# An adaptive FFN on one core: first loads of x in pieces, block 1's A by GpSimd gathers, third 2's weights held for B

## The chip, the cores and the metric

The kernel runs on one core of a Trainium2 chip. Its time is the device time in microseconds; of three runs of the kernel before, the median was 284.45. Inside the core, TensorE multiplies matrices, ScalarE and VectorE work on the results and on the inputs, GpSimd makes constants and issues gathers, and SyncE (SP) issues most of the plain transfers. All transfers run on the same 16 DMA engines.

## The reference

1024 tokens (32 sequences of 32 tokens, 512 features each) go through a gated FFN with adapters, and then through a second dense layer with masks:

```
gate = x Wg^T + 0.5 * Bg[l](Ag[l] x)      # l: one of 16 adapters, chosen per sequence; rank 16
up   = x Wu^T + 0.5 * Bu[l](Au[l] x)      # 1376 columns each
act  = silu(gate) * up
down = act Wd^T + 0.5 * Bd[l](Ad[l] act)  # back to 512
hits = softmax(down C^T / 0.1) > 0.01     # 64 centroids
out  = x + where(any hit of the token and any hit of the column's cluster, down W^T + bias, 0)
```

## The kernel before

The tokens are eight blocks of 128 (four sequences each), taken in four pairs. The 1376 gate and up columns are three thirds of 512, 512 and 352 columns. A step is one third of one pair: it multiplies both blocks of the pair with the gate and the up columns of the third into PSUM banks, adds the adapter's part (B), and then ScalarE's Silu and VectorE's product give the activations, which TensorE transposes at the start of the next step and ScalarE copies out of bank 7. After the twelve steps come the down projection and the dense layer, block by block.

All matrices are float32 and are multiplied as sums of two parts: ScalarE copies an operand to a rounded format (the high part, `split_hi`, L232), VectorE subtracts that from the operand (the low part, `split_lo`, L235), and TensorE does three products (high by high, high by low, low by high). So each operand passes ScalarE and VectorE, in program order, before TensorE may use all of it. `chunk` (L834) is three such matmuls, for one of the four slices of 128 features, one block and gate or up.

Each engine runs its own list of instructions in order, and semaphores tie the lists together. The order around the change is written out by hand in `first_steps` of ScalarE and VectorE, in `first_step` and `second_step` of TensorE, and in the heads of the lists of SP and GpSimd:

SP issues block 0's x, the weights of third 0 in eight pieces (gate or up by four slices, 256 KB each), block 1's x, block 0's four A matrices (after the indices have come), then third 1's four pieces of 512 KB (L267) and, once the third of these has landed, third 2's four of 352 KB. (The title counts the thirds from 1; the code from 0. Third 2 of the title is `load_w(1, c)`.)

GpSimd makes a lane count, a block of ones for the warm-up, and the constants: an identity and a mask (five instructions, `consts`). Then, once VectorE has the row numbers, it gathers B of step 0 (`b_gu[0]`, L356), waits for the third piece of the second third's weights, and gathers B of step 1.

ScalarE issues the two index loads, loads its function table, does a small warm activation that waits for `consts`, and goes through the splits; between them it issues block 1's four A matrices (`load_adapter`, L238 and L239).

TensorE does 42 small matmuls on the ones (`warm_up`), then the first step by pieces as they come. Near its end `adapters_in` (L819) multiplies x by A for both blocks; VectorE masks and splits the result, `adapters_T` (L828) transposes it, ScalarE copies it (`copy_tT`), and `add_lora` (L851) multiplies it by B. `second_step` then does the second third with transposes of the first step's activations (`transpose_act`, L811) after the second and the fourth slice of the gate part; the second group needs bank 7 to have been copied out by ScalarE, whose list has `split_b_hi` of the next B and two weight splits ahead of that copy.

Of the kernel before, what the change touches and what calls it, by code (L numbers as in the profile page):

```python
# [26 lines left out]
I32 = mybir.dt.int32  # L27
# [4 lines left out]
P = 128  # L32
# [22 lines left out]
SOFT = [(0, BLOCKS - 2), (BLOCKS - 2, BLOCKS - 1), (BLOCKS - 1, BLOCKS)]  # L55
WARM_UPS = 42
COUNTS = 0
# [5 lines left out]
def build(nc, xT, x_tok, idx, idx_rows, wgu, wdT, ffnT, a_gu, a_dn, b_gu, b_dn, bias, assign, out):  # L63
    ctx = ExitStack()

    def sb(name, shape, dt=F32):
        return ctx.enter_context(nc.sbuf_tensor(name, shape, dt))

    def sem(name):
        return ctx.enter_context(nc.semaphore(name))  # L70
# [25 lines left out]
    b_rows = sb("b_rows", [P, BLOCKS], I32)  # L96
    pair_rows = sb("pair_rows", [P, PAIRS], I32)
    row_max = sb("row_max", [P, BLOCKS])
    row_sum = sb("row_sum", [P, BLOCKS])
# [47 lines left out]
    ld_w = [[sem(f"ld_w{j}_{c}") for c in range(HC if j else 2 * HC)] for j in range(THIRDS)]  # L147
    ld_idx, ld_idx_rep = sem("ld_idx"), sem("ld_idx_rep")
    ld_wd = [sem(f"ld_wd{k}") for k in range(3)]
# [81 lines left out]
    def split_hi(eng, dst, src):  # L231
        return eng.activation(dst, src, ACT.Copy)  # L232

    def split_lo(eng, dst, src, hi):
        return eng.tensor_tensor(dst, src, hi.bitcast(F32), ALU.subtract)  # L235
# [14 lines left out]
    def _(sp):  # L250
        def load_x(i, u, n):
            sp.dma_start(x_raw[:, u, :, :], xT.rearrange("(c p) t -> p c t", p=P)[:, :, bass.ds(n * P, P)]).then_inc(ld_x[u], 16)
# [6 lines left out]
        def load_ad(q, n):  # L259
            sp.wait_ge(ld_idx, 16)  # L260
            for b in range(BPB):
                l = sp.value_load(idx_sb[0:1, bass.ds(n * BPB + b, 1)], min_val=0, max_val=LORAS - 1)
                sp.dma_start(ad_raw[q][:, b, :, :].rearrange("p k r -> p (k r)"),
                             a_dn[bass.ds(l, 1), :, :].rearrange("l p n -> (l p) n")).then_inc(ld_ad[q], 16)

        def load_w(j, c):
            sp.dma_start(w_staged(j, c), wgu[j][c * P:(c + 1) * P, :]).then_inc(ld_w[j][c], 16)  # L267


        load_x(0, 0, 0)  # L270
        load_w0(sp, 0, 0)
        load_w0(sp, 0, 1)
        load_x(0, 1, 1)
        for c in range(2, HC):
# [4 lines left out]
        for c in range(2, HC):  # L279
            load_w0(sp, 1, c)  # L280
        for c in range(HC):
            load_w(1, c)
# [48 lines left out]
    def _(pool):  # L331
        pool.iota(lane[:, :], pattern=[[0, 1]], base=0, channel_multiplier=1).then_inc(rows_step, 1)
        pool.memset(ones[:, :], 1.0).then_inc(ones_ready, 1)
        pool.memset(ident[:, :], 0.0).then_inc(consts, 1)
        pool.memset(own_batch[:, :, :, :], LORA_SCALE).then_inc(consts, 1)
# [7 lines left out]
        pool.affine_select(out=own_batch[:, :, :, :], in_=own_batch[:, :, :, :], compare_op=ALU.is_ge, fill=0.0,  # L343
                           base=SEQ - 1, pattern=[[0, 2], [SEQ, BPB], [0, 2 * RANK]], channel_multiplier=-1).then_inc(consts, 1)
        pool.wait_ge(rows_ready, 2)

# [33 lines left out]
    def _(act):  # L380
        def split_x_hi(i, v, first=False):
            act.wait_ge(ld_x[v], 16 * i + 16)
            if not first:
                act.wait_ge(x_used, 2 * i + v - 1)
            split_hi(act, x_split[:, v, 0, :], x_raw[:, v, :, :].rearrange("p c t -> p (c t)")).then_inc(x_hi, 1)

        def split_w_hi(j, c0=0, c1=None):
# [33 lines left out]
        def first_steps():  # L421
            split_x_hi(0, 0, first=True)
            split_w_hi(0, 0, 2)
            split_x_hi(0, 1, first=True)
            act.wait_ge(ld_idx, 16)
            for b in range(BPB):
                split_w_hi(0, 2 + b, 3 + b)
                load_adapter(act, 1, 1, b, ld_a[1])
            split_w_hi(0, 2 + BPB, 2 * HC)
            split_b_hi(0, 0, first=True)  # L430
            split_w_hi(1, 0, 1)
            copy_tT(0)
            split_w_hi(1, 1, HC)

# [87 lines left out]

        act.dma_start(idx_rep[:, :], idx_rows).then_inc(ld_idx_rep, 16)
        act.dma_start(idx_sb[0:1, :], idx.rearrange("(a n) -> a n", a=1)).then_inc(ld_idx, 16)
# [52 lines left out]
    def _(dve):  # L577
# [5 lines left out]
        def adapter_rows():  # L583
            dve.wait_ge(rows_step, 2)
            dve.wait_ge(ld_idx_rep, 16)
            for u in range(2):
                own = slice(u * RB, (u + 1) * RB)
                dve.scalar_tensor_tensor(pair_rows[own, :], idx_rep[own, u:BLOCKS:2], float(RANK),
                                         rank_row[own, :].to_broadcast([RB, PAIRS]), ALU.mult, ALU.add).then_inc(rows_ready, 1)
            dve.scalar_tensor_tensor(b_rows[:, :], idx_rep[:, :], float(RANK),  # L590
                                     rank_row[:, :].to_broadcast([P, BLOCKS]), ALU.mult, ALU.add).then_inc(rows_ready, 1)

        def split_x_lo(i, v):
# [38 lines left out]
        def first_steps():  # L632
            split_x_lo(0, 0)
            split_w_lo(0, 0, 2)
            split_x_lo(0, 1)
            adapter_rows()
            split_w_lo(0, 2, 2 * HC)
            dve.wait_ge(consts, 5)
            split_b_lo(0, 0)
            adapters_in(0)  # L640
            split_w_lo(1)
# [162 lines left out]
    def _(pe):  # L804
# [9 lines left out]
        def adapters_in(i):  # L814
            for v in range(2):
                pe.wait_ge(ld_x[v], 16 * i + 16)
                pe.wait_ge(ld_a[v], 16 * BPB * (i + 1))
                for c in range(HC):
                    last = pe.matmul(bank[6][:, v * P:(v + 1) * P], x_raw[:, v, c, :], a_raw[:, v, :, c, :],  # L819
                                     start=(c == 0), stop=(c == HC - 1))  # L820
            last.then_inc(t_done, 1)
# [38 lines left out]
        def first_step():  # L860
            pe.wait_ge(x_hi, 1)
            pe.wait_ge(w_hi, 1)
            chunk(0, 0, 0, 0, products=((0, 0),))
            pe.wait_ge(x_lo, 1)
            chunk(0, 0, 0, 0, products=((1, 0),))
            pe.wait_ge(w_lo, 1)
            chunk(0, 0, 0, 0, products=((0, 1),))
            pe.wait_ge(w_lo, 2)
            chunk(0, 0, 0, 1)
            pe.wait_ge(x_lo, 2)  # L870
            for c in range(2):
                chunk(0, 0, 1, c)
            for gu in range(2):
                for c in range(0 if gu else 2, HC):
                    if gu and c == HC - 1:
                        adapters_in(0)
                    pe.wait_ge(w_lo, w_count(0, c, gu))
                    for u in range(2):
                        chunk(0, gu, u, c)
            adapters_T(0)  # L880
            pe.wait_ge(tT_copied, 1)
            add_lora(0, 0)
# [207 lines left out]
```

## Time and profile before

| | |
|---|---|
| median of three runs | 284.45 us |
| the profiled execution | 284.63 us, of which 282.6 us are the span of the trace |
| TensorE matmuls | busy 269.5 us, 95% of the span |
| VectorE, ScalarE, GpSimd | busy 116.7, 106.3 and 33.0 us |
| data moved | 29.21 MB, 103 GB/s over the span |

Times in the trace are microseconds from the start of the span. A row of a timeline gives start, duration (from the first start to the last end where several are merged), engine, line, operation, what it writes and reads, how many, and in brackets how long the engine had been idle before and what ended that. ACTq and SPq are the issuing side of ScalarE's and SyncE's transfers.

### The profile page before, as it was taken

How to read it: one execution, taken by the hardware profiler on the slowest of the kernel's cores; microseconds unless marked ns; L12 is line 12 of the kernel's file. 1: busy time of each engine (PE TensorE's matmuls, PEld its weight loads, DVE VectorE, ACT ScalarE, POOL GpSimd, SP SyncE). 2: the span in 40 equal slices, each digit the busy share in tenths (PEclk: the TensorE clock that was granted, in tenths of full speed). 3: DMA queues.
4: the chain of work that ended last, by engine and by line, in shares of the span. 5: the costliest groups of instructions: out<-in, count | busy, mean ns of one | idle time of the engine just before them, and what ended most of it. 6: DMA issues, size and time to landing. Idle time of an engine off the chain costs nothing.

```text
span 282.6 us, 4935 instructions
## 1 busy us (share of the span) xinstructions
PE 269.5 (95%) x1743; PEld 242.3 (86%) x1743; DVE 116.7 (41%) x224; ACT 106.3 (38%) x204; POOL 33.0 (12%) x39
## 2 busy tenths in 40 slices
PE   7978999999999999999999999999999999999990
PEld 6766789887798878798878899999999999999980
DVE  2638720503024112124053395452616344353666
ACT  4537523313034222223153597342432515151344
POOL 2211002100020100021000100331112130311000
PEclk9999999999999999999999999999999999999997
DMA  6899404131013239241203231513123130202008
GB/s 208 257 353 363 117 1 151 51 93 58 0 27 125 79 94 348 78 148 37 65 0 124 93 94 50 138 36 119 60 67 87 39 106 19 74 0 75 2 0 297
DMA packets 22511, 29.21 MB, mean 103 GB/s; under 512 B 2242, under 2 KB 14530, under 8 KB 22498
## 3 DMA queue, kind: packets, MB, share of 16 engines
q1 hardware_dynamic: 19664, 21.04, 23.5%
q0 software_dynamic: 2112, 7.73, 8.4%
q10 hardware_dynamic: 722, 0.27, 0.3%
q8 instruction: 7, 0.11, 0.2%
q14 instruction: 6, 0.05, 0.1%
HBM read 26.94 MB, written 2.10 MB: 103 GB/s over the span
## 4 chain that ended last, share of the span: by engine, by line
PE 88%; DMA 4%; ACT 2%; DVE 1%; ACTq 1%; issue 1%; SPq 0%; DVEq 0%
PE bank L834 39%; PE bank L925 25%; PE bank L953 9%; PE bank L851 6%; PE bank L811 3%; DMA a_raw<-a_gu 3%; PE bank L819 2%; DMA x_raw<-xT 2%; PE bank L940 1%; PE bank L947 1%; ACT bank L573 1%; DVE w_split L235 1%; ACT w_split L232 1%; PE bank L828 1%; ACTq L239 0%
## 5 line engine op out<-in xcount | busy, mean ns | idle before, releaser
L834 PE MATMUL bank<-w_split,x_split 128*128 128x512 f32 (+1 forms) x576 | 128.5, 375 | 1.2 <-DVE w_split L235 1.2
L834 PEld LDWEIGHTS bank<-w_split,x_split 128*128 128x128 f32 x576 | 101.3, 188 | 19.2 <-issue 3.6
L925 PE MATMUL bank<-w_split,b_split 128*128 128x288 f32 (+1 forms) x336 | 49.4, 298 | 0.0
L925 PEld LDWEIGHTS bank<-w_split,b_split 128*128 128x128 f32 (+1 forms) x336 | 45.2, 188 | 0.0
L630 DVE TENSOR_TENSOR act_stage<-act_stage,bank 128x512 f32<-128x512 f32 (+1 forms) x24 | 14.1, 627 | 64.8 <-PE bank L851 53.3
L418 ACT ACTIVATE act_T<-bank 128x512 f32<-128x512 f32 (+5 forms) x32 | 13.9, 462 | 44.8 <-PE bank L811 44.8
L412 ACT ACTIVATE act_stage<-bank 128x512 f32<-128x512 f32 (+1 forms) x24 | 12.0, 551 | 40.3 <-PE bank L851 40.3
L925 PE MATMUL bank<-w_split,at_first 128*128 128x288 f32 x192 | 26.9, 296 | 0.0
L925 PEld LDWEIGHTS bank<-w_split,at_first 128*128 128x128 f32 x192 | 25.8, 188 | 0.2 <-issue 0.2
L356 POOL DMA_INDIRECT b_raw<-b_gu,pair_rows x12 | 11.9, 992 | 117.8 <-DVE b_split L235 100.6
L953 PE MATMUL bank<-w_split,b_split 128*128 128x288 f32 x168 | 24.2, 296 | 0.0
L953 PEld LDWEIGHTS bank<-w_split,b_split 128*128 128x128 f32 x168 | 22.8, 188 | 0.0
L235 DVE TENSOR_TENSOR b_split<-act_T,b_split 128x512 fp32r<-128x512 f32 (+2 forms) x24 | 11.1, 490 | 19.4 <-ACT b_split L232 18.8
L851 PE MATMUL bank<-b_split,t_T 64*128 64x512 f32 (+1 forms) x144 | 18.2, 384 | 0.7 <-ACT t_T L407 0.7
L491 ACT ACTIVATE t_T<-bank 128x128 fp32r<-128x128 f32 x8 | 2.2, 278 | 39.7 <-PE bank L932 39.7
L851 PEld LDWEIGHTS bank<-b_split,t_T 64*128 64x128 f32 x144 | 12.1, 184 | 5.8 <-issue 3.4
L371 POOL DMA_INDIRECT b_raw<-b_dn,b_rows x8 | 8.8, 1096 | 68.9 <-DVE x_split L235 40.4
L235 DVE TENSOR_TENSOR w_split<-act_T,w_split 128x512 fp32r<-128x512 f32 (+2 forms) x16 | 13.5, 870 | 4.9 <-ACT w_split L232 4.9
L235 DVE TENSOR_TENSOR x_split<-x_raw,x_split 128x512 fp32r<-128x512 f32 x8 | 5.5, 693 | 23.2 <-ACT x_split L232 23.1
L235 DVE TENSOR_TENSOR b_split<-b_raw,b_split 128x1024 fp32r<-128x1024 f32 (+1 forms) x12 | 13.3, 1111 | 3.5 <-ACT b_split L232 3.5
L363 POOL TENSOR_TENSOR act_T<-wd_raw,act_T 128x512 f32<-128x512 f32 x8 | 10.3, 1286 | 37.2 <-DMA act_T<-x_tok 37.2
L811 PE MATMUL bank<-ident,act_stage 128*128 128x128 f32 (+1 forms) x88 | 13.6, 273 | 0.5 <-DVE act_stage L630 0.5
(84 smaller groups left out, 223.9 us busy)
## 6 DMA issues: line engine op xcount, KB each, us to landing
x_raw<-xT SPq DMA_DIRECT2D x8, 256.0 KB, 2.9
act_T<-wgu SPq DMA_DIRECT2D x8, 256.0 KB, 4.7
act_T<-wgu SPq DMA_DIRECT2D x4, 512.0 KB, 8.3
wd_raw<-wdT SPq DMA_DIRECT2D x2, 1024.0 KB, 6.8
act_T<-x_tok SPq DMA_DIRECT2D x8, 256.0 KB, 3.4
out<-act_T SPq DMA_DIRECT2D x8, 256.0 KB, 2.2
a_raw<-a_gu SPq DMA_DIRECT2D x28, 64.0 KB, 1.8
act_T<-wgu SPq DMA_DIRECT2D x4, 352.0 KB, 4.5
```

The source lines that it names most:

```text
L235: return eng.tensor_tensor(dst, src, hi.bitcast(F32), ALU.subtract)
L356: pool.indirect_dma_start(out=b_raw[:, B_HOME[j], 0:2 * WIDTH[j]], out_offset=None, in_=b_gu[j], in_offset=bass.IndirectOffsetOnAxis(ap=pa ...
L363: pool.tensor_tensor(act_T[:, m, 0:H], bias_rep, act_T[:, m, H:2 * H], ALU.add).then_inc(xb_ready, 1)
L371: pool.indirect_dma_start(out=bd_raw, out_offset=None, in_=b_dn, in_offset=bass.IndirectOffsetOnAxis(ap=b_rows[:, n:n + 1], axis=0)).then_ ...
L412: act.activation(act_stage[:, u, 0:WIDTH[j]], acc(j, 0, u), ACT.Silu).then_inc(silu_done, 1)
L418: last = act.activation(act_T[0:rws, 2 * i + u, k0 * P:(k0 + kn) * P], bank[7][0:rws, o:o + kn * P], ACT.Copy)
L630: dve.tensor_tensor(stage, stage, acc(j, 1, u), ALU.mult).then_inc(act_done, 1)
L811: last = pe.transpose(bank[7][0:w, k * P:(k + 1) * P], act_stage[:, u, k * P:k * P + w], ident[:, :])
L834: last = pe.matmul(acc(j, gu, u), x_part(u, xs, c), w_part(j, c, ws, gu), start=(c == 0 and (xs, ws) == (0, 0)), stop=False)
L851: last = pe.matmul(acc(j, gu, u), t_T[own, gu, ts, :], b_split[own, v, bs, gu * w:(gu + 1) * w], start=False, stop=(bs == 1))
L925: last = pe.matmul(bank[2 * q + half][:, 0:HALF], at_part(as_, k, k + 1)[0:r, :], wd_split[0:r, k, ws, wd_cols(q, half)], start=(k == 0 an ...
L953: last = pe.matmul(bank[4 + half][:, 0:cols], stationary[:, ds_, c * P:(c + 1) * P], ffn_split[:, c, ws, half * HALF:half * HALF + cols], ...
```

## The change

SP no longer loads x of blocks 0 and 1 whole. ScalarE's queue issues the first slice (128 features, 64 KB) of each block ahead of everything else; SP issues the other three slices of each, behind the first and behind the second piece of weights. The splits of x follow: first slices of both blocks, the first weight piece, and the rest one by one between the weight pieces. TensorE starts with the products of the first slice of both blocks, in the order in which the splits come.

The two index loads: `idx_rep` goes from ScalarE's queue to GpSimd's, and GpSimd also loads all indices to all partitions (`idx_all`). Both stand behind the block of ones and ahead of the other constants. VectorE works out the rows of block 1's A matrices from `idx_all`, and GpSimd gathers the four matrices ahead of B's gather; ScalarE's four loads of them between the splits are gone.

SP waits for B of step 0 to land before it issues the weights of the second third.

The adapter projection stands two slices ahead of the end of the first step instead of one, with its transposes one slice ahead of the end; VectorE's part of it comes before the low part of B. The warm-up has 36 matmuls instead of 42.

```diff
-WARM_UPS = 42
+WARM_UPS = 36
...
 SP:
-        load_x(0, 0, 0)
         load_w0(sp, 0, 0)
+        load_x_rest(0)
         load_w0(sp, 0, 1)
-        load_x(0, 1, 1)
+        load_x_rest(1)
         for c in range(2, HC):
             load_w0(sp, 0, c)
...
         for c in range(2, HC):
             load_w0(sp, 1, c)
+        sp.wait_ge(ld_b[0], 16)
         for c in range(HC):
             load_w(1, c)
...
 GpSimd:
         pool.memset(ones[:, :], 1.0).then_inc(ones_ready, 1)
+        pool.dma_start(idx_all[:, :], idx.partition_broadcast(P)).then_inc(ld_idx_all, 16)
+        pool.dma_start(idx_rep[:, :], idx_rows).then_inc(ld_idx_rep, 16)
         pool.memset(ident[:, :], 0.0).then_inc(consts, 1)
...
+        pool.wait_ge(a_rows_ready, 1)
+        for b in range(BPB):
+            pool.indirect_dma_start(
+                out=a_raw[:, 1, b, :, :].rearrange("p c r -> p (c r)"), out_offset=None, in_=a_gu.rearrange("l p n -> (l p) n"),
+                in_offset=bass.IndirectOffsetOnAxis(ap=a_rows[:, b:b + 1], axis=0)).then_inc(ld_a_first, 16)
         pool.wait_ge(rows_ready, 2)
...
 ScalarE, first_steps:
-            split_x_hi(0, 0, first=True)
-            split_w_hi(0, 0, 2)
-            split_x_hi(0, 1, first=True)
-            act.wait_ge(ld_idx, 16)
-            for b in range(BPB):
-                split_w_hi(0, 2 + b, 3 + b)
-                load_adapter(act, 1, 1, b, ld_a[1])
-            split_w_hi(0, 2 + BPB, 2 * HC)
+            split_x_first_hi(0)
+            split_x_first_hi(1)
+            split_w_hi(0, 0, 1)
+            split_x_rest_hi(0)
+            split_w_hi(0, 1, 2)
+            split_x_rest_hi(1)
+            split_w_hi(0, 2, 2 * HC)
             split_b_hi(0, 0, first=True)
-            split_w_hi(1, 0, 1)
             copy_tT(0)
-            split_w_hi(1, 1, HC)
+            split_w_hi(1)
...
-        act.dma_start(idx_rep[:, :], idx_rows).then_inc(ld_idx_rep, 16)
+        for u in range(2):
+            act.dma_start(x_raw[:, u, 0, :], xT[0:P, u * P:(u + 1) * P]).then_inc(ld_x_first[u], 16)
         act.dma_start(idx_sb[0:1, :], idx.rearrange("(a n) -> a n", a=1)).then_inc(ld_idx, 16)
...
 VectorE, adapter_rows and first_steps:
+            dve.wait_ge(ld_idx_all, 16)
+            dve.scalar_tensor_tensor(a_rows[:, :], idx_all[:, BPB:2 * BPB], float(P), lane[:, :].to_broadcast([P, BPB]),
+                                     ALU.mult, ALU.add).then_inc(a_rows_ready, 1)
             dve.wait_ge(ld_idx_rep, 16)
...
-            split_x_lo(0, 0)
-            split_w_lo(0, 0, 2)
-            split_x_lo(0, 1)
+            split_x_first_lo(0)
+            split_x_first_lo(1)
+            split_w_lo(0, 0, 1)
             adapter_rows()
+            split_x_rest_lo(0)
+            split_w_lo(0, 1, 2)
+            split_x_rest_lo(1)
             split_w_lo(0, 2, 2 * HC)
             dve.wait_ge(consts, 5)
+            adapters_in(0)
             split_b_lo(0, 0)
-            adapters_in(0)
             split_w_lo(1)
...
 TensorE, first_step:
-            pe.wait_ge(x_hi, 1)
             pe.wait_ge(w_hi, 1)
-            chunk(0, 0, 0, 0, products=((0, 0),))
-            pe.wait_ge(x_lo, 1)
-            chunk(0, 0, 0, 0, products=((1, 0),))
+            for u in range(2):
+                pe.wait_ge(x_first_hi, u + 1)
+                chunk(0, 0, u, 0, products=((0, 0),))
+            for u in range(2):
+                pe.wait_ge(x_first_lo, u + 1)
+                chunk(0, 0, u, 0, products=((1, 0),))
             pe.wait_ge(w_lo, 1)
-            chunk(0, 0, 0, 0, products=((0, 1),))
-            pe.wait_ge(w_lo, 2)
-            chunk(0, 0, 0, 1)
-            pe.wait_ge(x_lo, 2)
-            for c in range(2):
-                chunk(0, 0, 1, c)
+            for u in range(2):
+                chunk(0, 0, u, 0, products=((0, 1),))
             for gu in range(2):
-                for c in range(0 if gu else 2, HC):
+                for c in range(0 if gu else 1, HC):
+                    if gu and c == HC - 2:
+                        adapters_in(0)
                     if gu and c == HC - 1:
-                        adapters_in(0)
+                        adapters_T(0)
                     pe.wait_ge(w_lo, w_count(0, c, gu))
                     for u in range(2):
+                        if not gu:
+                            pe.wait_ge(x_lo, u + 1)
                         chunk(0, gu, u, c)
-            adapters_T(0)
             pe.wait_ge(tT_copied, 1)
             add_lora(0, 0)
```

## Rows read from the trace of the kernel before

**Rows 1.** The page, busy time of the engines: us, share of the span, instructions.

```profile
PE 269.5 (95%) x1743; PEld 242.3 (86%) x1743; DVE 116.7 (41%) x224; ACT 106.3 (38%) x204; POOL 33.0 (12%) x39
```

**Rows 2.** Waits of TensorE from 28 us on: total, times, longest.

```profile
PE bank L811 <- DVE act_stage L630: 0.5, 1, 0.5
```

**Rows 3.** TensorE's timeline from 0 to 45 us.

```profile
1.21 4.63 PE L858 MATMUL bank<-ones 128*128 128x128 bf16 x42 [1.21 <-POOL ones L333]
5.63 0.96 PE L834 MATMUL bank<-w_split,x_split 128*128 128x512 f32 x3
7.76 9.21 PE L834 MATMUL bank<-w_split,x_split 128*128 128x512 f32 x39 [1.17 <-DVE w_split L235]
...
19.95 1.13 PE L819 MATMUL bank<-a_raw,x_raw 128*128 128x128 f32 x8 [2.08 <-DMA a_raw<-a_gu]
...
23.90 1.66 PE L851 MATMUL bank<-b_split,t_T 64*128 64x512 f32 x12 [0.69 <-ACT t_T L407]
...
28.98 0.66 PE L811 MATMUL bank<-ident,act_stage 128*128 128x128 f32 x4 [0.47 <-DVE act_stage L630]
...
32.24 0.60 PE L811 MATMUL bank<-ident,act_stage 128*128 128x128 f32 x4
```

**Rows 4.** The chain of waits, 0 to 50 us: start, us, what.

```profile
12.07 7.75 DMA a_raw<-a_gu
```

**Rows 5.** GpSimd's timeline from 0 to 48 us.

```profile
2.48 0.45 POOL L343 TENSOR_SCALAR_AFFINE_SELECT own_batch<-own_batch 128x256 f32<-128x256 f32 x1
9.01 1.50 POOL L356 DMA_INDIRECT b_raw<-b_gu,pair_rows  x1 [6.09 <-DVE b_rows L590]
20.40 0.95 POOL L356 DMA_INDIRECT b_raw<-b_gu,pair_rows  x1 [9.89 <-DMA act_T<-wgu]
21.65 0.95 POOL L356 DMA_INDIRECT b_raw<-b_gu,pair_rows  x1 [0.30 <-issue]
```

**Rows 6.** ScalarE's timeline from 0 to 48 us.

```profile
0.79 0.43 ACTq L523 DMA_DIRECT2D idx_rep<-idx_rows  x1
...
1.83 1.28 ACT L526 ACT_TABLE_LOAD   x1 [1.83 <-issue]
3.12 0.20 ACT L526 ACTIVATE warm<-ident 128x1 f32<-128x1 f32 x1
...
6.36 0.63 ACT L232 ACTIVATE w_split<-act_T 128x512 fp32r<-128x512 f32 x1 [1.14 <-DMA act_T<-wgu]
...
17.23 1.06 ACT L232 ACTIVATE b_split<-b_raw 128x1024 fp32r<-128x1024 f32 x1 [2.42 <-DMA b_raw<-b_gu,pair_rows]
...
27.55 1.06 ACT L232 ACTIVATE b_split<-b_raw 128x1024 fp32r<-128x1024 f32 x1
...
29.85 0.60 ACT L418 ACTIVATE act_T<-bank 128x512 f32<-128x512 f32 x1
```

**Rows 7.** Transfers issued near 0.8, 20.1, 20.4, 42.3, 52.8; last number: us to landing.

```profile
x_raw<-xT SPq DMA_DIRECT2D x1, 256.0 KB, 3.1
...
act_T<-wgu SPq DMA_DIRECT2D x1, 352.0 KB, 3.0
...
b_raw<-b_gu,pair_rows POOLq DMA_INDIRECT x1, 5.9
...
b_raw<-b_gu,pair_rows POOLq DMA_INDIRECT x1, 4.5
...
b_raw<-b_gu,pair_rows POOLq DMA_INDIRECT x1, 3.4
```

**Rows 8.** VectorE's timeline from 0 to 48 us.

```profile
8.76 0.17 DVE L590 SCALAR_TENSOR_TENSOR b_rows<-idx_rep,rank_row 128x8 int32<-128x8 int32 x1
8.84 0.69 DVE L235 TENSOR_TENSOR w_split<-act_T,w_split 128x512 fp32r<-128x512 f32 x1
...
24.83 3.50 DVE L235 TENSOR_TENSOR w_split<-act_T,w_split 128x1024 fp32r<-128x1024 f32 x3 [1.25 <-ACT w_split L232]
```

**Rows 9.** All engines' busy time, 24 to 26 us; last number: GB/s.

```profile
24.00:26.00 2.00, 2.00 (x14) 1.41 (x15) 1.17 (x2) 2.00 (x3) 0.00 (x0) 1.00 1.04 411
```

More of the change, by code:

```diff
@@ L97, in build @@
     pair_rows = sb("pair_rows", [P, PAIRS], I32)
+    idx_all = sb("idx_all", [P, BATCH], I32)
+    a_rows = sb("a_rows", [P, BPB], I32)
     row_max = sb("row_max", [P, BLOCKS])
@@ L147, in build @@
     ld_w = [[sem(f"ld_w{j}_{c}") for c in range(HC if j else 2 * HC)] for j in range(THIRDS)]
-    ld_idx, ld_idx_rep = sem("ld_idx"), sem("ld_idx_rep")
+    ld_idx, ld_idx_rep, ld_idx_all = sem("ld_idx"), sem("ld_idx_rep"), sem("ld_idx_all")
+    ld_x_first = [sem(f"ld_x_first{u}") for u in range(2)]
+    x_first_hi, x_first_lo, a_rows_ready = sem("x_first_hi"), sem("x_first_lo"), sem("a_rows_ready")
+    ld_a_first = sem("ld_a_first")
     ld_wd = [sem(f"ld_wd{k}") for k in range(3)]
@@ L264, in load_ad, with load_x_rest @@
                              a_dn[bass.ds(l, 1), :, :].rearrange("l p n -> (l p) n")).then_inc(ld_ad[q], 16)
+        def load_x_rest(u):
+            sp.dma_start(x_raw[:, u, 1:HC, :], xT.rearrange("(c p) t -> p c t", p=P)[:, 1:HC, u * P:(u + 1) * P]).then_inc(ld_x[u], 16)
         def load_w(j, c):
             sp.dma_start(w_staged(j, c), wgu[j][c * P:(c + 1) * P, :]).then_inc(ld_w[j][c], 16)
-        load_x(0, 0, 0)
         load_w0(sp, 0, 0)
+        load_x_rest(0)
         load_w0(sp, 0, 1)
-        load_x(0, 1, 1)
+        load_x_rest(1)
         for c in range(2, HC):
@@ L380, in _, with split_x_hi, split_x_first_hi, split_x_rest_hi @@
     def _(act):
-        def split_x_hi(i, v, first=False):
+        def split_x_hi(i, v):
             act.wait_ge(ld_x[v], 16 * i + 16)
-            if not first:
-                act.wait_ge(x_used, 2 * i + v - 1)
+            act.wait_ge(x_used, 2 * i + v - 1)
             split_hi(act, x_split[:, v, 0, :], x_raw[:, v, :, :].rearrange("p c t -> p (c t)")).then_inc(x_hi, 1)
+        def split_x_first_hi(v):
+            act.wait_ge(ld_x_first[v], 16)
+            split_hi(act, x_split[:, v, 0, 0:P], x_raw[:, v, 0, :]).then_inc(x_first_hi, 1)
+        def split_x_rest_hi(v):
+            act.wait_ge(ld_x[v], 16)
+            split_hi(act, x_split[:, v, 0, P:HC * P], x_raw[:, v, 1:HC, :].rearrange("p c t -> p (c t)")).then_inc(x_hi, 1)
         def split_w_hi(j, c0=0, c1=None):
@@ L591, in adapter_rows, with split_x_first_lo, split_x_rest_lo @@
                                      rank_row[:, :].to_broadcast([P, BLOCKS]), ALU.mult, ALU.add).then_inc(rows_ready, 1)
+        def split_x_first_lo(v):
+            dve.wait_ge(x_first_hi, v + 1)
+            split_lo(dve, x_split[:, v, 1, 0:P], x_raw[:, v, 0, :], x_split[:, v, 0, 0:P]).then_inc(x_first_lo, 1)
+        def split_x_rest_lo(v):
+            dve.wait_ge(x_hi, v + 1)
+            split_lo(dve, x_split[:, v, 1, P:HC * P], x_raw[:, v, 1:HC, :].rearrange("p c t -> p (c t)"), x_split[:, v, 0, P:HC * P]).then_inc(x_lo, 1)
         def split_x_lo(i, v):
@@ L816, in adapters_in @@
                 pe.wait_ge(ld_x[v], 16 * i + 16)
-                pe.wait_ge(ld_a[v], 16 * BPB * (i + 1))
+                if v == 0:
+                    pe.wait_ge(ld_a[0], 16 * BPB * (i + 1))
+                elif isinstance(i, int) and i == 0:
+                    pe.wait_ge(ld_a_first, 16 * BPB)
+                else:
+                    pe.wait_ge(ld_a[1], 16 * BPB * i)
                 for c in range(HC):
```

## The prediction

> **What bounds the kernel now.** I read the page's busy shares first: TensorE is busy 269.5 of 282.6 us [rows 1], so the kernel is bound by it, and a change can gain only where it stands idle. The list of waits says where: after 28 us TensorE waits once for other engines, 0.5 us [rows 2]. All that can be won lies in front of that. TensorE's timeline [rows 3] shows it: warm-up matmuls from 1.21, three matmuls at 5.63, idle for 1.17 until 7.76, 39 matmuls to 16.97, half of the adapter projection, idle for 2.08, the other half at 19.95, idle for 0.69 ahead of the B matmuls at 23.90, and for 0.47 ahead of the first activation transposes at 28.98. The chain of waits [rows 4] puts the largest of these on one transfer: the last of block 1's A matrices, issued by ScalarE between its splits, lands 7.75 us later. From 28.98 TensorE runs through; its second group of transposes starts at 32.24. That start is the yardstick below: whatever comes earlier there is won for the whole run, since nothing behind it waits.
>
> The profiled execution took 284.63, its span 282.6; the median of the runs is 284.45. I make the sum on 284.63 and take 0.18 off for the median.
>
> **Where the work starts.** Ahead of its first split ScalarE waits for GpSimd's constants. These end at 2.48 + 0.45 = 2.93 [rows 5], and ScalarE's table load ends at 3.11 [rows 6], so now they cost nothing. The change puts two plain GpSimd transfers ahead of them, and a third issue ahead of the table load: 0.43 + 0.05 [rows 6], table ready at 3.59. The trace has no plain transfer on GpSimd. Bounds: nothing, if GpSimd only sets them off, for the later table load would then hide them; and 1.24, the distance between two gathers in a row (20.40 and 21.65) [rows 5]. No gain is possible, since both are added. I take 0.48, the issue of the same small transfer (idx_rep) on ScalarE's queue [rows 6]. Constants end at 2.93 + 0.96 = 3.89, the warm activation (0.20, started 0.19 behind them) at 4.28. Two splits of 128 columns follow; between 0.20 for one column and 0.63 for 512 [rows 6] that makes 0.31 each; then the first weight piece, 0.63: TensorE starts at 5.55, against 5.63. Their data is there: 3.1 us is what the whole first x took [rows 7], and the weight piece now leads its queue. Six fewer warm-ups take 6 x 0.11 = 0.66 off; they now end at 5.2, in time.
>
> **First step.** VectorE's weight splits take 0.69 for 512 columns, its index sums 0.17 [rows 8]. From 5.55 it does the first low part (to 6.24), four index sums (6.9; the first, for the gathers, at 6.4), three quarters of an x split (0.55, 7.45), the second weight piece (8.15). That piece's data comes as now, at 6.36 [rows 6]. TensorE does six matmuls early instead of three and goes on at 8.15 instead of 7.76. Then 42 matmuls at 9.21/39 = 0.236 (9.91), 16 adapter matmuls at 1.13/8 (2.26), four transposes (0.60) and 0.1 of slack [rows 3] end at 21.0; the mask and split arithmetic and the copy of the transposed adapters lie beside the last two weight pieces, 1.42 each. So B is applied at 21.0 instead of 23.90: 2.9 us earlier. Block 1's projection comes at about 16.4; its last gather is issued by 11.1, and the slowest answer in the rows for an idle machine is 4.5 us [rows 7]: no wait. If that cover is gone, it costs its excess over 16.4.
>
> **What is late next.** The gathers stand ahead of B's gather on GpSimd, and third 2's weights now wait on SP for B. GpSimd starts 0.28 behind the index sum, at 6.7. Each gather takes 0.95 and 0.30 until the next [rows 5]. The first gather of the kernel took 1.50: VectorE was in a split from 8.84 to 9.53, and 9.53 + 0.95 is 10.48, near its end at 10.51 [rows 5, 8]. So I let a gather wait for the VectorE instruction under way, by 0 to 0.55, and take 0.2 (VectorE is busy about 60% there) for the three that meet splits. The Trainium skill, SBUF — State Buffer, section "Who interferes with whom", has the rule: a VectorE instruction with two SBUF inputs keeps off a GpSimd instruction that reads SBUF until it ends. The one stretched row agrees; without the rule the gain below would be 1.5 instead of 0.9.
>
> B's gather starts at 6.7 + 4 x 1.25 + 0.6 = 12.3 (9.01 before). It lands 3.4 later as the smallest third alone, 4.5 as a large one with another behind it [rows 7]; by size (160 KB more at 411 GB/s [rows 9]) I take 3.8: 16.1. Before, ScalarE had it at 17.2 [rows 6]; the queue that held it then is what the hold removes. Its splits (1.06 and 3.50/3 = 1.17) [rows 6, 8] end before 21.0.
>
> Now third 2's weights are issued at 16.1 instead of from 10.39 on. A lone 352 KB piece lands in 3.0 [rows 7]; a 512 KB one 0.4 later, each further one 1.28 (512 KB at 411 GB/s): the first at 19.5, the third at 22.05, the fourth at 23.35. Before, the third was in at 20.0. TensorE, after B's matmuls (1.66) and two chunks (2.83), would be ready for the first transposes at 25.5, but the last piece must be split by ScalarE (1.06) and VectorE (1.17) ahead of the gate product (0.69, as any pass over 512 columns) in their queues: 26.3, a wait of 0.8. The third piece also releases the next B gather (0.4 later, as 20.40 against 20.0). That one lands 5.9 later with third 3's weights beside it [rows 7]: 28.35. ScalarE's split of it stands ahead of two weight splits and the copy that frees the transpose bank; from its start at 27.55 to the copy's end at 30.45 is 2.9 [rows 6]. So the bank is free at 31.25, while TensorE is ready at 26.3 + 0.60 + 2.83 = 29.7 and waits 1.5. The second transposes start at 31.3 instead of 32.24: **0.9 us won**, though 2.9 were won before. In short, the second start is B's landing + 15.2, and the kernel gains 17.0 minus B's landing. Behind it third 3's weights come some 2 us later than now, but TensorE needs them only after two more projections (over 7 us). 284.63 - 0.9 = 283.73; for the median 283.55, say 283.6.
>
> **The rivals.** (1) B's chain doesn't bind, and TensorE sets the pace: 25.5 + 0.60 + 2.83 = 28.9 instead of 32.24, 3.3 us won, 281.1. It needs B by 13.7, that is gathers of some 0.8 each; every pair in the rows is 1.24 apart. Chance 0.12.
> (2) Slower: GpSimd's two plain transfers cost what its gathers cost. Then constants end at 5.4, ScalarE, the index sum, the gathers, B and third 2's weights all come 1.5 later, and the second transposes at 32.8: 0.6 lost, 285.1; with B taking 4.5, 285.8. It decides against the change from 0.93 a transfer on. For it: every descriptor list that GpSimd makes in this trace takes at least 0.94. Against it: these transfers look up no indices and move 4 to 16 KB. Chance 0.2. The Trainium skill, in the same page's section "A bandwidth-pool intuition that's wrong", gives about 620 ns for such a transfer alone; by that alone the sum would be a gain of 0.6, and no row here shows it.
> (3) The change doesn't do what it says: B, behind four gathers, still takes 4.5, lands at 16.8, and 0.2 is won: 284.25, no change. For it: the other two large gathers issued in pairs. Against it: nothing else is in the queues. Chance 0.18.
>
> **How the numbers follow.** My forecast has 0.5 (its own range 282.0 to 284.1: plain transfers at nothing, unstretched gathers and B in 3.4 give a gain of 2.4; the lower end leaves 0.35). About 0.2%, 0.57 us, is what a measurement here can tell from no change. Faster: rival 1 and most of the forecast, 0.55. Same: the forecast's lower edge and most of rival 3, 0.25. Slower: rival 2, 0.2. The range runs from 281.8, short of rival 1's end, to 285.2, past rival 2's first price.
>
> **What would show it.** Constants' end on GpSimd (3.9 or 5.4); TensorE's first real matmul (5.5); B applied near 21; B's landing near 16; then idle time of TensorE ahead of the first and second activation transposes, about 0.8 and 1.5, the second released by ScalarE's copy. I am wrong in the mechanism if TensorE has no idle time there, or if it waits for block 1's A; in the size, if B's landing and the second start do not keep 15.2 us apart.

## The result

The changed kernel is slower: 291.08 us (median of four runs, 289.87 to 291.71) against 284.43 for the kernel before on the same chip, a ratio of 1.0218 with a 95% interval of 1.0173 to 1.0264. The forecast was 283.6, in a range of 281.8 to 285.2: its direction and its range both missed. Ratios leave out runs in a slower state of the chip, of which e2 below had one (288.88). The profiled execution took 291.71, its span 289.6.

The page of the kernel after: busy time, share and instructions of each engine, and the granted clock in 40 slices of 7.2 us.

```profile
PE 272.6 (94%) x1737; PEld 244.0 (84%) x1737; DVE 117.2 (40%) x227; ACT 106.3 (37%) x206; POOL 39.2 (14%) x45
PEclk9799969999999999999999999999999999999996
```

Against [rows 1], TensorE has six instructions fewer and is busy 3.1 us longer. The clock row says why: it dips in the second slice and in the sixth. TensorE's timeline of the kernel after shows both places (start, us, instruction, idle time ahead of it and what ended it); it answers to [rows 3].

```profile
6.32 1.67 PE L873 MATMUL bank<-w_split,x_split 128*128 128x512 f32 x6 [1.41 <-ACT w_split L237]
9.76 8.71 PE L873 MATMUL bank<-w_split,x_split 128*128 128x512 f32 x30 [1.76 <-DVE w_split L240]
18.30 1.95 PE L858 MATMUL bank<-a_raw,x_raw 128*128 128x128 f32 x16
...
23.72 1.65 PE L890 MATMUL bank<-b_split,t_T 64*128 64x512 f32 x12
...
29.30 0.66 PE L845 MATMUL bank<-ident,act_stage 128*128 128x128 f32 x4 [0.96 <-DVE act_stage L661]
...
36.85 1.09 PE L845 MATMUL bank<-ident,act_stage 128*128 128x128 f32 x4 [4.13 <-ACT act_T L439]
37.59 7.76 PE L873 MATMUL bank<-w_split,x_split 128*128 128x512 f32 x24
```

The wait for block 1's A is gone, the 16 adapter matmuls run in one go, and B is applied 0.18 earlier than before. But the second activation transposes start at 36.85 instead of 32.24, behind an idle time of 4.13 that was not there before. That start was named as the yardstick. Behind it the span has another 289.6 - 36.85 = 252.75 us, where the kernel before had 282.6 - 32.24 = 250.36: a second loss of 2.4 us, though TensorE never waits again. The windows of TensorE name it (us, PE busy and matmuls, granted clock, DMA share, GB/s):

```profile
34.00:36.00 2.00, 0.00 (x0) 0.78 0.41 119
...
38.00:40.00 2.00, 2.00 (x6) 0.50 0.55 160
...
42.00:44.00 2.00, 2.00 (x10) 1.00 0.00 0
```

The granted clock is 0.50, that is 1.2 instead of 2.4 GHz, from some 35 us, inside the idle time, to 42. The loss in the profiled execution is thus 4.6 at the second transposes and 2.4 in the clock, together the 7.0 by which the spans differ.

What the transposes waited for is read from the chain of waits of the kernel after (start, us, what), which answers to [rows 4]:

```profile
1.47 5.56 DMA idx_all<-idx
...
7.58 1.01 POOL a_raw L358
...
13.14 4.05 DMA b_raw<-b_gu,pair_rows
...
18.06 6.63 DMA act_T<-wgu
...
24.95 8.84 DMA b_raw<-b_gu,pair_rows
...
33.81 1.06 ACT b_split L237
34.87 1.36 ACT w_split L237 x2
36.22 0.49 ACT act_T L439
```

It is one string: the index load, four A gathers, B's gather, third 2's weights (which the hold, SP's new wait for B, ties to B), the next B gather (which waits for third 2's third piece), its split on ScalarE, two weight splits, and only then the copy that frees the transpose bank.

### The profile page after: what moved, and what is told of

Read it like the earlier page. It is cut to its first block, busy times and chain, and to the rows that moved or that the text cites. A ratio compares the mean times of both kernels' runs of the same rounds, so it can differ in the third digit from the quotient of the medians.

```text
span 289.6 us, 4911 instructions
## 1 busy us (share of the span) xinstructions
PE 272.6 (94%) x1737; PEld 244.0 (84%) x1737; DVE 117.2 (40%) x227; ACT 106.3 (37%) x206; POOL 39.2 (14%) x45
## 4 chain that ended last, share of the span: by engine, by line
PE 84%; DMA 9%; ACT 2%; POOL 2%; issue 1%; ACTq 0%; DVE 0%; SPq 0%; DVEq 0%; POOLq 0%
PE bank L873 37%; PE bank L965 24%; PE bank L993 8%; PE bank L890 5%; DMA b_raw<-b_gu,pair_rows 4%; PE bank L845 3%; DMA act_T<-wgu 2%; DMA idx_all<-idx 2%; PE bank L858 2%; POOL a_raw L358 1%; PE bank L980 1%; ACT bank L593 1%; PE bank L987 1%; ACT w_split L237 0%; PE bank L867 0%
## 5 line engine op out<-in xcount | busy, mean ns | idle before, releaser
L873 PE MATMUL bank<-w_split,x_split 128*128 128x512 f32 (+1 forms) x576 | 132.2, 382 | 3.2 <-DVE w_split L240 1.8
L873 PEld LDWEIGHTS bank<-w_split,x_split 128*128 128x128 f32 x576 | 103.8, 193 | 22.3 <-issue 3.2
L370 POOL DMA_INDIRECT b_raw<-b_gu,pair_rows x12 | 12.5, 1042 | 114.1 <-DVE b_split L240 101.8
L433 ACT ACTIVATE act_stage<-bank 128x512 f32<-128x512 f32 (+1 forms) x24 | 11.9, 549 | 42.3 <-PE bank L890 42.3
L240 DVE TENSOR_TENSOR b_split<-act_T,b_split 128x512 fp32r<-128x512 f32 (+2 forms) x24 | 11.7, 515 | 19.6 <-ACT b_split L237 19.0
L845 PEld LDWEIGHTS bank<-ident,act_stage 128*128 128x128 f32 (+1 forms) x88 | 11.0, 143 | 7.2 <-issue 4.5
L240 DVE TENSOR_TENSOR x_split<-x_raw,x_split 128x512 fp32r<-128x512 f32 (+2 forms) x10 | 5.8, 584 | 24.4 <-ACT x_split L237 24.4
```

The lines of the kernel that those rows point to most:

```text
L370: pool.indirect_dma_start(out=b_raw[:, B_HOME[j], 0:2 * WIDTH[j]], out_offset=None, in_=b_gu[j], in_offset=bass.IndirectOffsetOnAxis(ap=pa ...
L433: act.activation(act_stage[:, u, 0:WIDTH[j]], acc(j, 0, u), ACT.Silu).then_inc(silu_done, 1)
L845: last = pe.transpose(bank[7][0:w, k * P:(k + 1) * P], act_stage[:, u, k * P:k * P + w], ident[:, :])
L873: last = pe.matmul(acc(j, gu, u), x_part(u, xs, c), w_part(j, c, ws, gu), start=(c == 0 and (xs, ws) == (0, 0)), stop=False)
```

## The experiments

The theory: the hold and the gathers together make one string of transfers, and its end holds up the copy on ScalarE; the long idle time then halves the clock. All twelve kernels were timed beside the kernel before.

**The hold left out, and the hold alone.**

```diff
 e1, after without the hold:
-        sp.wait_ge(ld_b[0], 16)
 e2, before with the hold, ahead of third 2's weights:
+        sp.wait_ge(ld_b[0], 16)
```

> The changed kernel without SP's wait for B ahead of third 2's weights. Theory (the hold sets the chain: second activation transposes = landing of B + 19.7 in the changed kernel): third 2's weights are issued from 10.4 again and their third piece is in at about 20 instead of 24.7; B shares the queues and lands at 19 to 21 instead of 17.2; the second transposes start between 31 and 33, TensorE stands idle there less than 1 us, and the time is 284 to 286. Rival 1 (GpSimd's gathers beside VectorE's splits are slow by themselves): the next B gather still takes 8.8, the second transposes stay later than 34, and the time stays over 288. Rival 2 (without the hold B is the one that is late, as the hold's author may have had it): B lands after 22, the B matmuls start after 25, and the time is 286 to 288.

Measured: 285.37, ratio 1.0017 (0.9971 to 1.0062). The transposes start at 33.74 without a wait, at full clock. So the loss goes with the hold, and the time is the theory's. But B now lands at 22.6, behind third 2's weights, where 19 to 21 had been expected, and the transposes start later than 33, so there the second rival was nearer; block 1's A is late again (TensorE waits 1.59 for it). The rest of the change gains nothing.

> The kernel before with the hold alone. B's gather starts at 9.0 as before and, with nothing else in the queues, lands near 13.2 instead of 17.2. Theory: third 2's weights are then issued at 13.2 and the third piece is in 7.5 later, at 20.7 (before 20.0), the next B 6 to 9 later; the second transposes start at 32.3 to 35 and the time is 284.5 to 287.5. Rival 1 (the hold is harmless, the gathers of A are the loss): 283.5 to 284.7, second transposes at 32.2 or earlier.

Measured: 283.77, ratio 0.9956 (0.9915 to 0.9998). The theory missed, its rival held: B lands at 15.6, and the second transposes start at 30.97. The hold on its own does no harm. B was 1.6 earlier than in the kernel after, and both transfers that follow were shorter as well: third 2's third piece 6.1 behind B, the next B 6.0 (7.5 and 8.84 there).

**The idle time filled.** The 38 small matmuls added multiply the constant ones; their result is not used.

```diff
                     if gu == 0 and c % 2:
+                        if c == 3:
+                            fill(38)
                         transpose_act(0, c // 2, 1)
```

> The changed kernel with 38 small matmuls on the block of ones (some 4 us at full clock) put into TensorE's idle time ahead of the second activation transposes. They do no work that is used. Theory of the clock: the granted clock stays at 1.00 from 33 to 42 instead of falling to 0.50, the 24 matmuls after the second transposes take 5.7 to 6 instead of 7.8, the start of the second transposes stays at 36.9, and the time is 288.5 to 289.5 (2 less). Rival (the clock is no cause, those matmuls are slow for another reason, such as VectorE and ScalarE at work): they still take 7.8 and the time stays at 290.5 to 291.5.

Measured: 288.39, ratio 1.0122 (1.0081 to 1.0163). TensorE's timeline of this kernel:

```profile
30.82 2.29 PE L896 MATMUL bank<-ones 128*128 128x128 bf16 x38
34.99 0.63 PE L845 MATMUL bank<-ident,act_stage 128*128 128x128 f32 x4 [1.87 <-ACT act_T L439]
35.37 5.73 PE L873 MATMUL bank<-w_split,x_split 128*128 128x512 f32 x24
```

The same 24 matmuls take 5.73 instead of 7.76: 2.0 of the 2.4 us; the transposes ahead of them, 0.63 instead of 1.09, give the rest. The clock stayed full, so its loss hangs on the idle time, which without the filling would have been nearly as long as in the kernel after (the matmuls ahead end at 30.98, 4.0 before the transposes). The filling itself took 2.29, not some 4. The transposes, expected to stay at 36.9, came 1.9 earlier than in the kernel after, though the program is the same up to there: B lands at 17.1 and 17.2, but third 2's third piece came 1.4 sooner (the next B gather starts at 23.59, not 24.95). That part is variation between executions, and no run explains it.

**The copy moved ahead of the splits on ScalarE.**

```diff
                 silu(*prev, g)
+                if first and j == 1:
+                    copy_actT(*prev, 0, g)
                 split_b_hi(i, j, first)
...
-                copy_actT(*prev, 0, g)
+                if not (first and j == 1):
+                    copy_actT(*prev, 0, g)
```

> The changed kernel with one order changed in ScalarE's list: in the second step the copy that frees the transpose bank stands right behind the two Silu passes, ahead of the split of the next B and of two weight splits. Theory (TensorE's 4.1 us of idle time ahead of the second activation transposes come from the late next B, and only because that copy is queued behind it): the second transposes start 3.5 behind the first, at 32.5 to 33.5 instead of 36.9; the clock stays at full; the time falls from 291.1 to 284.5 to 286, though the next B still takes 7 to 9 us. Rival (whatever needs the next B pays for it later): the matmuls of the second B wait instead, and the time stays over 288.

Measured: 284.55, ratio 0.9993 (0.9959 to 1.0028). TensorE's timeline:

```profile
30.57 0.66 PE L848 MATMUL bank<-ident,act_stage 128*128 128x128 f32 x4 [1.81 <-DVE act_stage L664]
...
33.80 0.60 PE L848 MATMUL bank<-ident,act_stage 128*128 128x128 f32 x4
```

B was even later in this execution (18.17, against 17.19), and the next B's landing, near 34.8, was too. The transposes have no wait any more. So the lateness of the next B costs TensorE nothing by itself here; the copy queued behind its split makes it cost.

**Why B is late: its place behind the A gathers.** In e4 the index loads go first on ScalarE's queue and the index sums ahead of the splits. In e6 B's gather goes ahead of the A gathers; e7 is that with the copy moved as in e5.

```diff
 e4:
+        act.dma_start(idx_all[:, :], idx.partition_broadcast(P)).then_inc(ld_idx_all, 16)
+        act.dma_start(idx_rep[:, :], idx_rows).then_inc(ld_idx_rep, 16)
         for u in range(2):
             act.dma_start(x_raw[:, u, 0, :], xT[0:P, u * P:(u + 1) * P]).then_inc(ld_x_first[u], 16)
...
 e6 and e7: the wait for a_rows_ready and the four A gathers, now behind B's first gather
+            if g == 0:
+                pool.wait_ge(a_rows_ready, 1)
+                for b in range(BPB):
...
```

> The changed kernel with both index loads on ScalarE's queue (first there) and VectorE's index sums ahead of all splits, so that the gathers start at about 4.5 instead of 7.6. Theory: B lands 2 to 3 earlier (14.2 to 15.2), third 2's third piece too (22), and the second transposes come at 33.5 to 35 instead of 36.9: the start keeps its distance of 19 to 20 from B's landing, and the time is 286.5 to 288.5. Rival (the chain starts elsewhere, at the weights' own transfer rate or at ScalarE's splits): the second transposes stay at 36 to 37 and the time at 290 to 291.

Measured: 289.37, ratio 1.0132 (1.0075 to 1.0189). The expectation missed. B's gather starts at 11.28 instead of 13.14, but lands at 17.3, no earlier: it now took 6.0. The loads put ahead had pushed others back (idx_sb came later, with it the first A loads on SP and, at 11.87, the last weight pieces of the first third), and these were in the queues beside the gather; that they are what lengthened it is likely, but no run takes it apart.

> The changed kernel with B's gather ahead of the four gathers of A on GpSimd. Theory (dose and response: the second transposes start 17.5 to 20 behind B's landing): B's gather starts at about 8.8 instead of 13.1 and lands at 13 to 15 instead of 17.2; the second transposes start at 32 to 34.5; the time is 285.5 to 288.5. Block 1's A lands near 17.5 and TensorE waits for it at most 1 us, which the later wait hides. Rival (the gathers of A in front of B do not matter, B is slow because of the busy transfer queues): B lands after 16 and the time stays over 289.

Measured: 287.85, ratio 1.0112 (1.0055 to 1.0169). In the profiled execution, the shortest of four (285.32), B's gather starts at 8.22, B lands at 15.6, and TensorE still waits 2.18 ahead of the second transposes (32.94). The gather started 4.9 earlier than in the kernel after and landed 1.6 earlier, as it now took 7.4. An earlier B shortens the wait, but does not remove it.

> Both together: the changed kernel with B's gather first and the copy first. Theory (these two orders are the whole loss): second transposes at 31.5 to 33, bound by TensorE itself, no half clock after 30, time 283.5 to 285. Rival (the early part of the change costs by itself: late constants, late index sums): second transposes after 33 and time over 285.5.

Measured: 288.02, ratio 1.0112 (1.0049 to 1.0175). The expectation missed. B lands at 13.05, and the hold then releases third 2's weights into the time in which the A gathers move:

```profile
20.78 1.95 PE L862 MATMUL bank<-a_raw,x_raw 128*128 128x128 f32 x8 [2.89 <-DMA a_raw<-a_gu,a_rows]
```

The old wait is back, and the clock is halved behind it, from 21 to 24 us. In e6, whose program is the same up to there, B landed at 15.6 and TensorE did not wait for A. With the A gathers in GpSimd's queue, one of the two was late in most executions: B in the kernel after and e5, A here, both in e1.

**Third 3's weights held for the next B.**

```diff
-        sp.wait_ge(ld_w[1][HC - 2], 16)
+        sp.wait_ge(ld_b[1], 16)
         for c in range(HC):
             load_w(2, c)
```

> The changed kernel with third 3's weights held on SP until the next B (step 1's) has landed, instead of until third 2's third piece has. Theory (the next B takes 7 to 9 us because third 3's weights, issued at the same moment on SP's queue, are moved ahead of the gather's rows): it now lands 3.8 to 4.6 after its gather starts, with no other traffic but third 2's last piece. Third 3's first two pieces then come later than now, and their splits stand ahead of the copy, so the second transposes gain only part of it: 34 to 35.5 instead of 36.9, time 288 to 290. Rival (VectorE's splits slow the gather's descriptors): the next B still takes 7 or more, and the time rises over 292.

Measured: 290.15, ratio 1.0190 (1.0106 to 1.0275). The transfers show GpSimd's gathers, the next B and the one behind it, alone in the queues from 26 to 29 us (queue, packets, MB, share of the 16 engines), and the next B lands in 4.4 instead of 8.8:

```profile
q0 software_dynamic: 154, 0.58, 66.2%
```

In the kernel after, in the first three microseconds behind the gather's start, and then from 28.2 to 31:

```profile
q1 hardware_dynamic: 290, 0.74, 75.8%
...
q1 hardware_dynamic: 222, 0.52, 56.1%
q0 software_dynamic: 122, 0.45, 41.7%
```

From 25 to 28 no packet of the gather (q0) moved at all while third 3's weights (q1) did. The kernel before shows the same from 20.4 to 23.2, the first 2.8 us of the row that was carried over as 5.9 [rows 7]; no q0 stands there either:

```profile
q1 hardware_dynamic: 243, 0.63, 72.8%
```

So the weights beside the gather are what lengthens it, and the rival fails: VectorE's splits ran beside it in e9, too (from 25.63). But the late first packet does not tell 8.84 from 5.9. The difference lies behind it, 5.8 us (28.0 to 33.8) against 3.1 (23.2 to 26.3), and its cause stays open. The time did not fall, because the two weight splits on ScalarE then waited 3.79 for the weights that had been held, ahead of the same copy: the transposes started at 36.33, behind 4.14 of idle time, where 34 to 35.5 had been expected.

**The good parts alone.** e8 is the kernel before with the hold, the index sums behind the first weight piece, the projection moved up, VectorE's adapter work ahead of its B split, and the copy as in e5; A by ScalarE's queue, x and the index loads as before. e10 is e8 without the hold.

```diff
 e8, against before:
+        sp.wait_ge(ld_b[0], 16)
...
-            split_w_lo(0, 0, 2)
-            split_x_lo(0, 1)
+            split_w_lo(0, 0, 1)
             adapter_rows()
+            split_w_lo(0, 1, 2)
+            split_x_lo(0, 1)
...
-                    if gu and c == HC - 1:
+                    if gu and c == HC - 2:
                         adapters_in(0)
+                    if gu and c == HC - 1:
+                        adapters_T(0)
...
```

> The kernel before with four of the ideas and none of the rest: SP's hold of third 2's weights for B; VectorE's index sums right behind the first weight piece, so that B's gather starts at 6.5 to 7 instead of 9.0; the adapter projection one slice earlier with its transposes ahead of the last slice; the copy of the first transposes ahead of the next B's split on ScalarE. A stays with ScalarE's queue, x and the indices are loaded as before. Theory: B lands at 11.5 to 13, its matmuls start at 21 to 21.6 (before 23.9), the second transposes at 29 to 30 (before 32.24), time 281 to 282.5. Rival (block 1's A, still behind B in the queues, is late for the earlier projection): TensorE waits 1 to 2 us at its projection, time 282.5 to 284.

Measured: 281.34, ratio 0.9897 (0.9859 to 0.9935): faster than both kernels. TensorE's timeline:

```profile
15.59 1.95 PE L824 MATMUL bank<-a_raw,x_raw 128*128 128x128 f32 x16
...
21.01 1.66 PE L856 MATMUL bank<-b_split,t_T 64*128 64x512 f32 x12
...
28.70 0.60 PE L816 MATMUL bank<-ident,act_stage 128*128 128x128 f32 x4
```

B's gather starts at 6.54, B lands at 12.46, B is applied at 21.01, and from 7.87 on TensorE has no idle time that the timeline shows.

> The rebuilt kernel (e8) without SP's hold of third 2's weights for B. Theory (the hold pays only where B's gather is late; here B is gathered from 6.5 on, four microseconds before these weights are issued): B lands within 1 us of e8's 12.4, block 1's A is later by 1 to 3 us behind the weights, and TensorE waits for it 0 to 2 us at its projection: time 281.3 to 283.3. Rival (the hold is what makes e8 fast): 283.5 or more.

Measured: 285.54, ratio 1.0004 (0.9967 to 1.0041). The theory missed, its rival held: without the hold third 2's weights meet block 1's A.

```profile
20.09 2.04 PE L823 MATMUL bank<-a_raw,x_raw 128*128 128x128 f32 x8 [3.46 <-DMA a_raw<-a_gu]
```

The hold is worth 285.54 - 281.34 = 4.2 us in this kernel. What it holds back delays A here, by 3.46 us of TensorE's time; B lands at 11.7, as early as in e8. In e1 both were late.

**The change without its A gathers.** e11 loads block 1's A by ScalarE's queue as before and keeps the rest of the change; e12 also takes the other index load off GpSimd.

```diff
 e11:
-        pool.dma_start(idx_all[:, :], idx.partition_broadcast(P)).then_inc(ld_idx_all, 16)
...
-            split_w_hi(0, 2, 2 * HC)
+            act.wait_ge(ld_idx, 16)
+            for b in range(BPB):
+                split_w_hi(0, 2 + b, 3 + b)
+                load_adapter(act, 1, 1, b, ld_a[1])
+            split_w_hi(0, 2 + BPB, 2 * HC)
...
```

> The changed kernel with block 1's A loaded by ScalarE's queue as before: no gathers of A, no index load for them, everything else as changed (hold, x in pieces, idx_rep on GpSimd, projection moved up). Theory (the gathers ahead of B start the loss): B's gather starts at 8 to 8.6, B lands at 13 to 15, the second transposes at 30.5 to 33, time 283.5 to 285.5. Rival (the hold or the pieces of x lose by themselves): over 287.

Measured: 283.34, ratio 0.9948 (0.9918 to 0.9979). B's gather starts at 7.51, B lands at 14.01. TensorE's timeline:

```profile
20.89 1.66 PE L880 MATMUL bank<-b_split,t_T 64*128 64x512 f32 x12
...
29.97 0.63 PE L840 MATMUL bank<-ident,act_stage 128*128 128x128 f32 x4
```

So the rest of the change is a small gain; the four gathers, with their index load, turn it into a loss.

> The same without GpSimd's plain transfer: idx_rep on ScalarE's queue behind the two pieces of x. Theory (GpSimd's plain transfers cost the head about a microsecond): the constants end at 2.9 instead of 4.0, the warm activation starts at about 4.1 behind ScalarE's fourth issue and table load, TensorE's first real matmul at 5.6 to 6.0 instead of 6.2 to 6.3, the index sums are not delayed, and the time is 0.3 to 1.2 below e11's. Rival (the head is bound by the landing of x and the first weights, not by constants): start and time as in e11.

Measured: 284.19, ratio 0.9973 (0.9941 to 1.0005). GpSimd's constants end at 2.93 and ScalarE's warm activation starts at 4.11, yet the first real matmul starts at 6.28, as in e11 (6.30): the splits wait until 4.95 for x. The rival held: the landing of x and of the first weights bounds the head, not GpSimd. The time is 0.85 above e11's, not below it.

## Why the prediction was wrong

The structure was right and the outcome wrong. The string B, third 2's weights, next B, ScalarE's copy, transposes was forecast with the copy as what releases the second transposes. Its length was not. From the rows of the kernel after, against the forecast of 31.3 for the second transposes:

- Start of B's gather: 12.3 forecast, 13.14 measured, +0.84. Constants ended at 4.60, not 3.89, and the index sum for A at 7.31, not 6.4: VectorE's first weight split ended 0.75 later than forecast, at 6.99, and the load of the indices (`idx_all`), for which no landing time was taken, was in only at 7.03. GpSimd's timeline, answering to [rows 5]:

```profile
1.47 0.73 POOL L343 DMA_DIRECT2D idx_all<-idx  x1 [0.31 <-issue]
2.19 0.57 POOL L344 DMA_DIRECT2D idx_rep<-idx_rows  x1
...
4.15 0.45 POOL L354 TENSOR_SCALAR_AFFINE_SELECT own_batch<-own_batch 128x256 f32<-128x256 f32 x1
7.58 1.01 POOL L358 DMA_INDIRECT a_raw<-a_gu,a_rows  x1 [2.98 <-DVE a_rows L606]
...
10.24 1.35 POOL L358 DMA_INDIRECT a_raw<-a_gu,a_rows  x1 [0.30 <-issue]
...
24.95 1.11 POOL L370 DMA_INDIRECT b_raw<-b_gu,pair_rows  x1 [10.87 <-DMA act_T<-wgu]
26.36 1.98 POOL L370 DMA_INDIRECT b_raw<-b_gu,pair_rows  x1 [0.30 <-issue]
```

  The two plain transfers delay the constants by 4.60 - 2.93 = 1.67, 0.83 each where 0.48 was taken: below rival 2's point of 0.93, so its mechanism did not decide, though its sign came true. The gathers' cost was well sized: 13.14 - 7.58 = 5.56 for four, against 5.6.
- B's landing: 4.05 against 3.8, +0.25.
- Third 2's third piece, from B's landing: 7.5 against 5.95, +1.55. This step scatters: 6.1 in e2 and 6.2 in e3, 8.2 in e8 (where it cost nothing). In no kernel with the hold was it as short as 5.95.
- The next B gather's start behind that piece: 0.26 against 0.4, -0.14.
- **The next B's landing: 8.84 against 5.9, +2.94.** This step failed most. The 5.9 came from a row of the kernel before in which the same gather met third 3's weights [rows 7], and was carried over as a constant. That row was near the short end: the thirteen profiled kernels in which this gather meets those weights have 5.6 (e8), 5.9, 6.0, 6.1, 6.3, 7.1, 7.6, 7.6, 7.7, 8.2, 8.2, 8.3 (e3) and 8.8, and e9, without them, 4.4. What decides where in that range an execution falls, no run shows.
- ScalarE's splits and copy: 3.0 against 2.9, +0.1.

The sum is 5.54 of the 36.85 - 31.3 = 5.55. The half clock behind it, 2.4, stood in no term: a long wait was priced at its length. 5.55 + 2.4 less the 0.94 that was promised gives the 7.0 by which the spans differ.

Other steps:

- "the second start is B's landing + 15.2" failed: the distance was 36.85 - 17.19 = 19.7. As a constant it held the two terms that went wrong.
- "whatever comes earlier there is won for the whole run" held at full clock: behind the second transposes the span has 250.3 to 250.8 in the kernel before and in the profiled e1, e2, e3, e5, e6, e7, e8, e10, e11 and e12. It needs the clock as a second term: 252.75 in the kernel after, 251.9 in e9, 251.7 in e4.
- The waits of TensorE ahead of the two transposes were forecast as 0.8 and 1.5 and measured as 0.96 and 4.13.
- "Their data is there" failed for the first x. The split starts when x lands (ScalarE's timeline, then the transfers with KB and us to landing; they answer to [rows 6, 7]):

```profile
5.00 0.75 ACT L237 ACTIVATE x_split<-x_raw 128x128 fp32r<-128x128 f32 x2 [0.16 <-DMA x_raw<-xT]
```

```profile
x_raw<-xT ACTq DMA_DIRECT2D x2, 64.0 KB, 4.2
...
idx_all<-idx POOLq DMA_DIRECT2D x1, 16.0 KB, 5.6
idx_rep<-idx_rows POOLq DMA_DIRECT2D x1, 4.0 KB, 5.9
```

  A quarter of x landed after 4.2 where the whole had taken 3.1 [rows 7], and the first real matmul came at 6.32, not 5.55. The index loads were costed on GpSimd alone, and not for their landing: VectorE's index sums waited 0.78 for the second.
- B applied at 21.0: the kernel after had 23.72, since its first step met a gap of 1.76 and a half clock (30 matmuls in 8.71, against 7.09 in e11). The late chain hid this. Without the gathers the number came out, 20.89 in e11 and 21.01 in e8, but in e11 in part by luck: the 30 matmuls started at 8.55, not 8.15, and what followed was 0.5 shorter than its terms.
- Rival 1's pace of TensorE (28.9, 281.1 us) is e8's: 28.70 and 281.34. What the change aimed at was there to be had, with a B that lands at 12.46, as that rival demanded (by 13.7).
- No wait for block 1's A: right in the kernel after, but not by the gathers alone: without the hold (e1), and with the hold released early (e7), TensorE waited for it all the same.

What decided is therefore the lengthening of one string, and three kernels cut it at three places: without the gathers 283.34 (e11), without the hold 285.37 (e1), with the copy ahead of the splits 284.55 (e5). Open is what makes the two transfers scatter: with the same program up to there, third 2's third piece took 6.2 in e3 and 7.5 in the kernel after, and the next B 8.3 and 8.8.

Two rules bear on the lengthening. The Trainium skill, DMA: Bandwidth & Descriptors, section "Queues, rings and completion order", says that each DMA engine takes turns between the queue rows that have work, packet by packet. From 28.2 to 31 us the trace agrees (56.1% and 41.7%); from 25 to 28, with no packet of the gather, nothing shows whether it was already queued; in the kernel before it was so for 2.8 us. The rule on two-input VectorE instructions that the prediction weighed (the Trainium skill, SBUF — State Buffer, section "Who interferes with whom") fits the gathers of 1.35 and 1.98, which started during VectorE's weight splits. The one of 1.98 ends at 28.34, 0.91 behind the start of VectorE's next split, about what a gather takes that meets none (0.94):

```profile
27.43 1.22 DVE L240 TENSOR_TENSOR w_split<-act_T,w_split 128x1024 fp32r<-128x1024 f32 x1
```

The four A gathers together cost what was allowed.

## What to carry to other kernels

When a hold ties one transfer to another, follow the string to its end and give each landing in it the range that its rows show under load, not one row's value; then ask which engine's in-order queue its last link blocks, and whether a copy that frees a buffer can go ahead of it. A wait on a kernel bound by TensorE may cost more than its length, since the clock can fall in it. Each part of a change of several parts deserves its own run: here the gathers hid a gain of 0.5% in the others (e11).

## What the runs showed of the hardware

- The clock fell from 2.4 to 1.2 GHz in or behind idle times of TensorE of 4.13 (after), 4.14 (e9), 3.46 (e10), 2.89 (e7) and 2.75 (e4), and not for 2.08 (before), 2.18 (e6) and 1.87 with filling ahead (e3). In the first step the length of a single gap does not sort them: the 30 matmuls behind gaps of 1.76 (after) and 2.29 (e5) took 8.71 and 8.72, those behind 2.72 (e1) 7.09.
- A plain transfer held GpSimd for 0.57 and 0.73, and two of them put what follows back by 1.67; and loads of 4 and 16 KB took 5.6 to 5.9 to land among the first weights, where the same 4 KB had taken 2.3 by ScalarE's queue in the kernel before.
- A gather of 512 KB that started beside a run of weight loads took 5.6 to 8.8 us to land, against 4.4 without them (e9). None of its packets moved in the first 2.8 us (before) and 3.0 (after); in e9 none in the first 1.8.
